# Copying two more chunks' y sums out of PSUM with ScalarE in a two-layer state-space image kernel

## The edit

In layer 0, `move_sums` now also copies the sums of groups 15 and 16 into `u[0]` (which is `yg[0]`), as it does for all earlier groups. VectorE's two gate multiplies inside the scans are gone; in the tail it gates those two chunks with one multiply of 1,536 columns in SBUF, then the last chunk from PSUM as before. The semaphore counts follow: TensorE waits for `y_moved` after groups 15 and 16, and `y_gated` counts 2 instead of 3.

```diff
-    "y_moved": (NG - NC, NG), "y_gated": (NC, 0),
+    "y_moved": (NG - 1, NG), "y_gated": (2, 0),
...
             def emptied(g):
 
-                if At.layer == 0 and g >= NG - NC:
-                    pe.wait_ge(sem["y_gated"], v("y_gated", g + 1 - (NG - NC)))
+                if At.layer == 0 and g == NG - 1:
+                    pe.wait_ge(sem["y_gated"], v("y_gated", 2))
                 else:
                     pe.wait_ge(sem["y_moved"], v("y_moved", g + 1))
...
             def move_sums(g):
 
                 s, p, j, k, c = group(g)
-                if At.layer == 0 and g >= NG - NC:
+                if At.layer == 0 and g == NG - 1:
                     return
...
-                    if At.layer == 0 and n == 4 and g > NG - NC:
-                        gate_sums(g - 1)
...
-            def gate_sums(g):
-
-                c = group(g)[4]
+            def gate_sums():
+
                 dve.wait_ge(sem["sz_ready"], v("sz_ready", 2))
-                dve.wait_ge(sem["y_summed"], v("y_summed", NS * (g + 1)))
-                dve.tensor_tensor(halves(chunk(yg[0], c)), y_part, halves(chunk(sz[0], c)), ALU.mult).then_inc(sem["y_gated"], 1)
+                dve.wait_ge(sem["y_moved"], v("y_moved", NG - 1))
+                dve.tensor_tensor(yg[0][:, CH:], yg[0][:, CH:], sz[0][:, CH:], ALU.mult).then_inc(sem["y_gated"], 1)
+                dve.wait_ge(sem["y_summed"], v("y_summed", NIT))
+                dve.tensor_tensor(halves(chunk(yg[0], 0)), y_part, halves(chunk(sz[0], 0)), ALU.mult).then_inc(sem["y_gated"], 1)
...
                 if layer == 0:
-                    gate_sums(NG - 1)
+                    gate_sums()
...
-                    pool.wait_ge(sem["y_gated"], v("y_gated", NC))
+                    pool.wait_ge(sem["y_gated"], v("y_gated", 2))
```

## The program it belongs to

```python
def step(h, inp):
    d_t, u_t, B_t, C_t = inp
    h = h * jnp.exp(d_t[..., None] * A) + (d_t * u_t)[..., None] * B_t[:, :, None, :]
    return (h, jnp.einsum('bkdn,bkn->bkd', h, C_t))
...
ys = ys + Ds[None, :, :, None] * xs
y = jnp.transpose(cross_merge(ys).reshape(B, -1, H, W), (0, 2, 3, 1))
y = y * jax.nn.silu(z)                      # layer 0; the gate
out = jnp.einsum('bhwe,de->bhwd', y, out_proj_w)
t = jax.nn.relu(bn(jnp.einsum('bhwc,oc->bhwo', y, e1_w) + e1_b, ...))
```

## The kernel as it stood

| | before |
|---|---|
| time, median of 3 runs | 27,556.77 us (27,552.04 to 27,568.83) |
| profiled execution, own time | 27,570.0 us |
| its span in the trace | 27,568.0 us |
| TensorE busy (matmul) | 24,621.9 us, 89% |
| VectorE busy | 24,583.8 us, 89% |
| ScalarE busy | 22,273.8 us, 81% |
| GpSimd busy | 20,787.2 us, 75% |
| granted TensorE clock, mean | 0.963 of full speed |

### Profiler output for the unedited kernel

One profiled execution on the slowest core, in us unless ns is written; L12 is line 12 of the kernel. 1 busy time (PEld: TensorE's weight loads), 2 busy tenths in 40 slices (PEclk: granted clock), 3 DMA queues, 4 the chain that ended last, 5 costly groups with the idle time before them and its releaser, 6 DMA issues.

```text
span 27568.0 us, 387465 instructions
## 1 busy us (share of the span) xinstructions
PE 24621.9 (89%) x96196; PEld 13553.2 (49%) x96196; DVE 24583.8 (89%) x17449; ACT 22273.8 (81%) x50725; POOL 20787.2 (75%) x12116
## 2 busy tenths in 40 slices
PE   8889988899888988899888998888998889988888
PEld 4445544455444544455444554444554445544444
DVE  8888988889888998889888998888998888988889
ACT  8777877788777887778777897777887778987778
POOL 7666966678666876679667797777887777977778
PEclk9999999999999999999999999999999999999999
DMA  4333533344333444335434454444444444544444
GB/s 151 122 124 126 165 125 124 126 138 155 124 126 125 151 142 123 125 125 166 124 120 134 139 164 133 133 134 134 151 151 132 133 134 134 166 135 132 134 134 147
DMA packets 1414947, 3763.82 MB, mean 137 GB/s; under 512 B 205408, under 2 KB 205536, under 8 KB 1412064
## 3 DMA queue, kind: packets, MB, share of 16 engines
q1 hardware_dynamic: 1412448, 3736.17, 42.7%
HBM read 3659.85 MB, written 47.19 MB: 134 GB/s over the span
## 4 chain that ended last, share of the span: by engine, by line
issue 30%; PE 29%; DVE 22%; ACT 14%; POOL 4%; DMA 1%; DVEq 0%; ACTq 0%; SPq 0%; POOLq 0%
PE ps L773 12%; DVE ps L1365 9%; DVE arena L1370 7%; ACT arena L1153 6%; PE ps L743 4%; ACT arena L1100 3%; DVE arena L549 3%; POOL arena L1493 2%; PE ps L761 2%; PE ps L779 1%; PE ps L778 1%; PE ps L628 1%; PE ps L783 1%; PE ps L684 1%; POOL arena L1540 1%
## 5 line engine op out<-in xcount | busy, mean ns | idle before, releaser
L1493 POOL TENSOR_TENSOR arena<-arena 128x768 f32<-128x768 f32 x9216 | 16562.7, 1823 | 1953.3 <-DVE arena L1370 1471.0
L773 PE MATMUL ps<-arena,consts 128*128 128x384 f32 x36864 | 13698.3, 495 | 368.6 <-ACT arena L1188 206.1
L1370 DVE TENSOR_TENSOR_SCAN arena<-arena,carry,ps 128x768 f32<-128x768 f32 x6144 | 10910.6, 1805 | 416.9 <-PE ps L743 260.9
L1100 ACT ACTIVATE arena<-arena,An 128x768 f32<-128x768 f32 x9216 | 8446.6, 930 | 661.5 <-POOL arena L1493 648.1
L773 PEld LDWEIGHTS ps<-arena,consts 128*128 128x128 f32 x36864 | 6352.6, 192 | 4056.0 <-issue 406.6
L1370 DVE TENSOR_TENSOR_SCAN arena<-arena,ps 128x768 f32<-128x768 f32 x3072 | 5302.7, 1747 | 463.5 <-PE ps L743 280.3
L1365 DVE TENSOR_TENSOR ps<-ps,arena 128x768 f32<-128x768 f32 x5344 | 5040.6, 943 | 544.3 <-PE ps L761 539.0
L1153 ACT ACTIVATE arena<-arena 128x64 f32<-128x64 f32 (+1 forms) x14976 | 4266.7, 367 | 588.9 <-PE ps L743 567.0
L743 PE MATMUL ps<-consts,arena 128*128 128x128 f32 x23232 | 3276.5, 277 | 1062.2 <-DVE arena L1370 745.4
L743 PEld LDWEIGHTS ps<-consts,arena 128*128 128x128 f32 x23232 | 2672.7, 142 | 2821.3 <-issue 1665.7
L1153 ACT ACTIVATE arena<-arena,bT 128x64 f32<-128x64 f32 (+1 forms) x13056 | 3789.6, 372 | 88.6 <-PE ps L743 66.8
(11 more groups left out here) (177 smaller groups left out, 19568.9 us busy)
## 6 DMA issues: line engine op xcount, KB each, us to landing
arena<-c_rows SPq DMA_DIRECT2D x6144, 384.0 KB, 3.8
arena<-c_rows SPq DMA_DIRECT2D x6144, 192.0 KB, 3.5
arena<-arena SPq DMA_DIRECT2D x384, 72.0 KB, 2.0
c_rows<-arena SPq DMA_DIRECT2D x96, 192.0 KB, 3.6
arena<-x SPq DMA_DIRECT2D x17, 864.0 KB, 4.6
arena<-mid SPq DMA_DIRECT2D x17, 864.0 KB, 4.5
mid<-arena SPq DMA_DIRECT2D x16, 864.0 KB, 4.7
out<-arena SPq DMA_DIRECT2D x16, 864.0 KB, 4.1
```

Of the source, the lines that this page charges most:

```text
L773: mm = pe.matmul(y_part[:, h, :], ident, hC[it % NH][:, h * SEG:(h + 1) * SEG], start=(n == 0), stop=(n == NS - 1))
L1100: act.activation(state_at[it % NW], delta[g % 2], ACT.Exp, scale=An[:, slot(s) * NS + n:slot(s) * NS + n + 1]).then_inc(sem["da_ready"], 1)
L1370: dve.tensor_tensor_scan(a[:, ::back], a[:, ::back], slots[it % 2][:, ::back], 0.0 if k == 0 else carry[:, n:n + 1], ALU.mult, ALU.add).th ...
L1493: pool.tensor_tensor(hC[it % NH], state_at[it % NW], Csb[b], ALU.mult).then_inc(sem["hc_ready"], 1)
```

## Timing with the edit

Change in run time: -0.43%.

The changed kernel takes 27,444.26 us (median of 6 runs, 27,442.73 to 27,447.59), the kernel before 27,555.83 us in the same comparison (6 runs, 27,552.04 to 27,596.68). That is 111.6 us less; the ratio is 0.9957, with a 95% interval of 0.9944 to 0.997. The profiled execution took 27,442.73 us, and its span is 27,440.5 us.

A forecast was written before the change was run, and what follows sets the result against it. Inside the scans VectorE, GpSimd and TensorE were taken to run almost full, so a hold-up on any one delays the image. Removing the boundary hold-ups gave 27,557 - 146 = 27,411 us, range 27,385 to 27,450 us.

The forecast's parts named there:

- the price of the boundaries: Two layer-0 chunk boundaries: chunks of 41.14 and 41.42 us should fall to layer 1's 36.73, giving back 9.1 us an image.
- room for the copy: Layer 1's chunk, as model for the boundaries: ScalarE is busy 33.7 of 36.7 us, copy included, and VectorE isn't held.
- The feared way to a slower kernel: ScalarE's queued copy frees PSUM as late as the gate, the 9.1 us stay, tail multiply overruns 1.3 us: 27,578 us.
- the new multiply hides in the tail: Tail: the 1,536-column SBUF multiply, estimated at 1.7 us, fits in VectorE's 4.71 us idle before its last gate.
- the last line of the sum: Whole kernel: 4.41 + 4.69 = 9.1 us in each of 16 images, 146 us off 27,557, giving 27,411 us.
- a multiply too long for the tail: Tail, beside GpSimd's last product: the new multiply would take 6.0 us, 1.3 us too long, 21 us in all.

## Looking back

### Why the forecast held, and where its sum was off

The main cause of the gain is that TensorE is let go earlier at two chunk boundaries of each layer-0 image. Before, VectorE read the finished sum only behind two more scans, TensorE could put no further sums into that PSUM area until then, its queue held the next broadcast too, and VectorE then idled 3.45 us for that broadcast. TensorE's rows of the kernel before show it, the sums (L773) and behind them the broadcast (L761):

```profile
732.41 2.63 PE L773 MATMUL ps<-arena,consts 128*128 128x384 f32 x4 [3.85 <-DVE arena L1382]
734.83 0.84 PE L761 MATMUL ps<-arena,consts_b 96*128 96x512 bf16 x2
```

TensorE stood idle 3.85 us for the gate, and the four matmuls behind it then took 2.63 us; in the changed kernel the same four take 1.53. So a part of the price was slow matmuls after the wait. With the two multiplies merely moved two scans ahead, and all work kept, the kernel took 27,497.8 us, about 70 us less than the kernel before. In the trace the two groups of the first image got 2.43 and 3.45 us shorter by this, of the 4.40 and 4.69 us that the change took off them.

The forecast read the price of the boundaries from layer 1's image, which did the same groups with ScalarE's copy: 9.1 us an image. That step was right. Groups 16 and 17 now take 36.74 and 36.73 us, where 36.73 was forecast, and summed over 16 images the stretch from group 16's first scan to the start of the last scan is 142.7 us shorter, 8.9 us an image.

That ScalarE would have room for the copy was right as well: its copy takes 0.77 us and starts within 0.15 us of the first of the two scans behind which the gate used to queue. The feared way to a slower kernel, a copy as late as the gate, didn't come.

That the new multiply hides in the tail was right in effect. It took the 1.7 us that were estimated, stretched GpSimd's last product from 1.81 to 3.24 us, and moved the last gate, the multiply of the last chunk in the tail, by 0.26 us an image. With the new multiply left out, the kernel took 27,443.7 us, the same time.

The step that failed is the last line of the sum, 16 x 9.1 = 146 us for the whole kernel, where 111.6 were measured. It took the rest of an image as unmoved. The mechanism was right and the size was not: in the two profiled executions, layer-0 images 4 to 13 (counted from 0) took 877.2 us on average before and 870.3 us after, 6.9 us less and not 9.1. The first four images saved more: over all 16 the difference is 129.3 us, 8.1 us an image, and the profiled execution of the kernel before was 14 us above that kernel's median. The means of images 4 to 13 show where 2 us went:

| mean of images 4 to 13, us | before | after |
|---|---|---|
| groups 16 and 17, to the start of the last scan | 83.69 | 74.75 |
| start of the last scan to the last gate | 6.52 | 6.78 |
| group 4 | 38.35 | 38.89 |
| last gate to the first scan of the next image | 171.69 | 172.56 |
| all other groups | 576.97 | 577.37 |
| whole image | 877.22 | 870.35 |

Group 4, which the change doesn't touch, is the plainest, though not the largest. Its stretch in image 9, first of the kernel before and then of the changed one:

```profile
8178.39:8216.73 38.34, 35.43 (x141) 19.25 (x139) 37.96 (x27) 36.54 (x102) 36.09 (x21) 1.00 0.55 169
```
```profile
8102.06:8141.52 39.46, 36.82 (x141) 20.17 (x139) 38.07 (x28) 36.58 (x102) 36.16 (x21) 0.96 0.58 164
```

The same 141 matmuls run partly at half clock in the changed kernel, and the group takes 1.1 us more. This holds for every second image: in images 8, 10 and 12 of the changed kernel group 4 takes 38.35 us as before, and those images take 870.1 us against 870.7 in images 9, 11 and 13. Nor is it one-sided: images 1 to 3 of the same execution of the kernel before took 880.7 us, with a half-clock stretch behind the last gate, and against those the change saves about 10 us an image. That the placement of half-clock stretches, with no change in the work, can set such differences is shown by the kernel that has ScalarE's copy but gates the two chunks between the scans: within one execution the same instructions took 873.8 us in eight images and 870.4 in the next seven, and of 3.49 us between two such images 2.80 sit in two stretches with a lower granted clock. That it made up all of the missing 2 us here is argued from this and not shown stretch by stretch. What makes a kernel settle on one placement stays open; a guess that images take only periods some 3.4 us apart failed on the two kernels whose last gate was done twice and three times.

The range, 27,385 to 27,450 us, held the time, near its upper end, and that was in part luck. What it allowed for there, a multiply too long for the tail, was priced at 21 us, which gives 27,432 us; it wasn't what moved the time, and nothing was named for the rest of the way to 27,450.

### What to carry to other kernels

Where one buffer is handed from TensorE to a reader and back, ask at which place of the reader's queue the read stands, not only how long it takes: here two multiplies of 0.93 us made two groups of an image 8.9 us longer, because they stood two scans behind the moment at which the sum was ready. If another part of the kernel does the same step with another engine, its rows give the price of the stage, waits included; the two durations alone would have given 1.9 us. Carry such a saving over to the whole kernel with a margin for what the clock gives or takes elsewhere: here 142.7 us in the stretch became 111.6 us in the kernel.

### What the runs showed of the hardware

A microsecond more that TensorE waits can cost an image two or three. One added multiply of 1.0 us before the expansion matmuls (e1 in the reference) made the images 2.7 us longer (2.0 to 3.5 by the single runs), two of them 4.8 us. With two added, 30 of those matmuls ran at a granted clock of 0.87 or 0.68 in the images shown, and their stretch took 13.12 or 16.07 us instead of 11.48. The length of the wait alone doesn't decide it: in the kernel before, the last gate came 6.52 us after the last scan's start in the first image and in image 9, and the stretch behind it took 13.17 us in the one and 11.48 in the other. At the two boundaries of the kernel before, the granted clock was 0.96 and 0.92 too, against 1.00 after the change.

The Trainium skill's page "TensorE: Matmul & The Clock Gate", Part 1, says that the slow clock is the default state and activity lifts it, and that the penalty of the ramp is under 1% of a typical kernel's span. The runs don't price all slow stretches together; the difference between two placements of them was 3.5 us of an 870 us image, 0.4%, and that is as much as half of what this change gave an image.
